# The end of a routing chain moved from SBUF to PSUM, in a fused recurrence and mixture-of-experts layer on eight cores

**Trace summary.** One profiled execution on the slowest core, in us unless ns is written; L12 is line 12 of the kernel. 1 busy time (PEld: TensorE's weight loads), 2 busy tenths in 40 slices (PEclk: granted clock), 3 DMA queues, 4 the chain that ended last, 5 costly groups with the idle time before them and its releaser, 6 DMA issues.

```text
span 130.3 us, 1392 instructions; the slowest of 8 cores (126.5 to 130.3 us)
## 1 busy us (share of the span) xinstructions
PE 118.6 (91%) x424; PEld 78.5 (60%) x424; DVE 89.2 (68%) x162; ACT 52.3 (40%) x97; POOL 55.5 (43%) x63
## 2 busy tenths in 40 slices
PE   6989991079999999999999999999999999999991
PEld 2357880063666677676766667676767666676680
DVE  0686999969629444676657497998657676796622
ACT  3148998003331454445381633342441633331100
POOL 3448899953240321026049861167374361210000
PEclk9999999555599999999999999999999999999999
DMA  3999998000000703403405107000000000000002
GB/s 88 124 321 303 318 327 310 6 0 5 0 0 0 230 11 60 181 0 55 189 8 170 72 0 209 32 0 3 0 0 5 0 0 0 0 0 0 0 0 81
DMA packets 2842, 10.12 MB, mean 78 GB/s; under 512 B 315, under 2 KB 1043, under 8 KB 2835
## 3 DMA queue, kind: packets, MB, share of 16 engines
q1 hardware_dynamic: 2835, 10.04, 25.6%
HBM read 9.78 MB, written 0.26 MB: 77 GB/s over the span
## 4 chain that ended last, share of the span: by engine, by line
PE 79%; DVE 14%; DMA 3%; POOL 1%; issue 1%; ACT 0%; DVEq 0%
PE p_y L903 31%; PE p_u L870 7%; PE p_u L869 7%; PE p_u L868 7%; DVE weight L786 6%; PE p_g L869 6%; PE p_g L868 6%; PE p_g L870 6%; DMA x_in<-x_tok 3%; PE p_s L869 2%; PE p_s L870 2%; PE p_s L868 2%; DVE route L729 2%; POOL rstd L390 1%; DVE x_norm L661 1%; PE p_s L880 1%
## 5 line engine op out<-in xcount | busy, mean ns | idle before, releaser
L684 DVE TENSOR_TENSOR up_w<-p_u,weight_T 128x512 f32<-128x512 f32 x38 | 26.2, 690 | 27.3 <-PE p_u L870 23.8
L420 POOL TENSOR_TENSOR w_lo<-raw_w,w_hi 128x512 fp32r<-128x512 f32 x22 | 28.1, 1282 | 32.5 <-ACT w_hi L520 32.5
L903 PE MATMUL p_y<-hid,raw_w 128*128 128x512 f32 x80 | 41.0, 598 | 0.0
L543 ACT ACTIVATE p_g<-p_g 128x512 f32<-128x512 f32 x31 | 18.1, 583 | 45.0 <-PE p_g L870 45.0
L868 PE MATMUL p_g<-x_hi,w_hi 128*128 128x512 f32 x37 | 26.9, 726 | 0.0
L700 DVE TENSOR_TENSOR hid<-p_g,up_w 128x512 f32<-128x512 f32 x30 | 20.6, 688 | 0.8
L903 PEld LDWEIGHTS p_y<-hid,raw_w 128*128 128x128 f32 x80 | 15.3, 193 | 4.1 <-issue 1.0
L870 PE MATMUL p_u<-x_lo,w_hi 128*128 128x512 f32 x44 | 17.7, 403 | 0.0
L868 PE MATMUL p_u<-x_hi,w_hi 128*128 128x512 f32 x44 | 17.7, 403 | 0.0
L869 PE MATMUL p_u<-x_hi,w_lo 128*128 128x512 f32 x44 | 17.7, 401 | 0.0
L869 PE MATMUL p_g<-x_hi,w_lo 128*128 128x512 f32 x37 | 14.8, 400 | 0.0
(11 more groups left out here) (167 smaller groups left out, 144.9 us busy)
## 6 DMA issues: line engine op xcount, KB each, us to landing
raw_w<-routed SPq DMA_DIRECT2D x10, 768.0 KB, 6.7
raw_w<-routed SPq DMA_DIRECT2D x1, 512.0 KB, 6.6
x_in<-x_tok SPq DMA_DIRECT2D x2, 128.0 KB, 3.3
raw_w<-routed SPq DMA_DIRECT2D x1, 256.0 KB, 8.7
raw_lru<-lru_mats SPq DMA_DIRECT2D x1, 256.0 KB, 8.8
x_res<-x_feat SPq DMA_DIRECT2D x1, 256.0 KB, 12.5
y_feat<-early_up SPq DMA_DIRECT2D x2, 128.0 KB, 1.8
small_in<-small SPq DMA_DIRECT2D x1, 242.0 KB, 4.5
```

The source lines that it names most:

```text
L420: pool.tensor_tensor(block_part(b, 1), raw_block(b), block_part(b, 0).bitcast(F32), ALU.subtract).then_inc(w_lo_ready, 1)
L543: act.activation(early_silus[u][0:rows(u), :] if u < EARLY else gate, gate, ACT.Silu).then_inc(silu_ready, 1)
L684: dve.tensor_tensor(up_w[:, u % UP_RING, :], banks[UP_BANK[u]][:, :], weight_T[:, :], ALU.mult).then_inc(up_ready, 1)
L903: pe.matmul(p_y[:, :], full_down(u), hid_place(u), start=first, stop=last).then_inc(y_done, 1)
```

**Timings so far.**

| what | value |
| --- | --- |
| time, median of 3 runs | 131.43 us (131.14 to 132.0) |
| time of the profiled execution | 132.04 us |
| its span, slowest core | 130.3 us (cores: 126.5 to 130.3) |
| TensorE busy | 118.6 us, 91% of the span |
| VectorE busy | 89.2 us, 68% |
| ScalarE busy | 52.3 us, 40% |
| GpSimd busy | 55.5 us, 43% |
| reciprocal of the sums, 128x4 | 0.18 us |
| TensorE waits in all for `weight` | 6.8 us, one wait |
| next longest wait of TensorE | 1.2 us, at the start |

**Reference program.**

```python
def _route(x, gate_w, gate_bias):
    scores = sigmoid(x @ gate_w.T)                         # T x 64
    scores_for_choice = scores + gate_bias[None, :]
    grp = scores_for_choice.reshape(T, 8, 8)
    group_scores = sum(top_k(grp, 2)[0], axis=-1)
    _, gidx = top_k(group_scores, 4)                       # 4 of 8 groups
    masked = where(emask > 0, scores_for_choice, 0.0)
    _, topk_idx = top_k(masked, 8)                         # 8 of 64 experts
    topk_w = take_along_axis(scores, topk_idx, axis=1)
    topk_w = topk_w / (sum(topk_w, axis=-1, keepdims=True) + 1e-20)
    topk_w = topk_w * 2.5
    ...

xn = _layernorm(x)
expert_out = vmap(lambda g, u, d: (silu(xn @ g.T) * (xn @ u.T)) @ d.T)(Wg, Wu, Wd)
x = x + recurrence(xn) + einsum('eth,te->th', expert_out, rw) + shared_mlp(xn)
```

**Change tried.** The masked scores and the chosen scores are written over `choice` in the PSUM bank `p_s`; the sum of the chosen scores is written over the first columns of `scores` there. Epsilon was the 65th column of `chosen_eps` in SBUF and so part of the sum; now it is added by a step of its own, in PSUM. The reciprocal stays in SBUF. The last multiply so reads `chosen` from PSUM and `w_inv` from SBUF. One memset of GpSimd goes.

```diff
+         "... chosen", "chosen_sum", "sum_eps", "sum_inv", "weight"]
...
-        chosen_eps = sb("chosen_eps", [P, SUB, E + 1])
...
-        sums = sb("sums", [P, 2, SUB])
+        sums = sb("sums", [P, SUB])
...
-        masked, masked_zero, struck = part(5), part(6), part(5)
-        chosen = chosen_eps[:, :, 0:E]
-        w_sum, w_inv = (sums[:, k, :] for k in range(2))
+        masked_zero, struck = part(6), part(5)
+        w_inv = sums[:, :]
...
         scores, choice = (p_s[:, k * SUB * E:(k + 1) * SUB * E] for k in range(2))
+        masked, w_sum = choice, scores[:, 0:SUB]
+        chosen = choice.rearrange("p (s e) -> p s e", e=E)
...
-            pool.memset(group_list[:, :, NG:LISTED], ABOVE_ALL)
-            pool.memset(chosen_eps[:, :, E:E + 1], WEIGHT_EPS).then_inc(filled, 1)
+            pool.memset(group_list[:, :, NG:LISTED], ABOVE_ALL).then_inc(filled, 1)
...
-            step(dve.tensor_reduce(w_sum, chosen_eps[:, :, :], AX.X, ALU.add))
+            step(dve.tensor_reduce(w_sum, chosen, AX.X, ALU.add))
             done("chosen_sum")
+            step(dve.tensor_scalar(w_sum, w_sum, WEIGHT_EPS, None, ALU.add))
+            done("sum_eps")
             step(dve.reciprocal(w_inv, w_sum))
             done("sum_inv")
             step(dve.tensor_tensor(weight[:, :, :, :], chosen.unsqueeze(3).to_broadcast([P, SUB, E, R]),
```

More of the change, by code:

```diff
@@ L43 @@
 ROUTE = ["choice", "pair_max", "quad_max", "group_max", "group_second", "group_score", "best_groups",
-         "groups_struck", "masked", "masked_zero", "top8", "struck", "chosen", "chosen_sum", "sum_inv", "weight"]
+         "groups_struck", "masked", "masked_zero", "top8", "struck", "chosen", "chosen_sum", "sum_eps", "sum_inv", "weight"]
 ANGLE = ["angle", "turns", "whole_turns", "less_a", "less_b", "clamped", "size"]
```

**Outcome.** Change in run time: -3.1%.

The changed kernel takes 126.94 us (126.81 to 127.93, 4 runs) against 131.55 us (131.14 to 132.0) before: ratio 0.9685, 95% interval 0.96 to 0.977. It is 4.6 us faster. The forecast was 122.9 us with a range of 120.2 to 126.2 us, so the direction was right and the gain was forecast at nearly twice its size. The profiled execution took 127.0 us, with spans from 121.5 us (core 5) to 125.2 us (core 1).

The account below looks back on a forecast made before the run. The prediction took TensorE, busy for 91% of the span, to set the kernel's end. Idle time of 6.8 us and 4.5 us of clock gave 11.3 us, less 2.8 us: 131.4 - 8.5 = 122.9 us, range 120.2 to 126.2.

Parts of the forecast that it names:

- The 8.31 us are a wait for GpSimd, not work: Multiply making `weight`, before the four transposes: both operands in SBUF, it waits for GpSimd; from PSUM about 0.7 us.
- The strongest rival: At that multiply: the 8.31 us belong to the doubly broadcast pattern and stay; +0.4 us, 131.8 us; within 1%: 0.03.
- The added step and PSUM cost up to 0.4 us: Before the multiply: epsilon's extra step (0.2 us) and PSUM may add 0.4 us; weights at 19.5 us, TensorE free at 19.97.
- 6.8 us of idle time go, and at a steady clock another 4.5 us: TensorE at the transposes: the whole idle time goes; the 9.6 us worked after it at clock 0.53 become 5.1 us.
- The products of units 5 to 7 wait about 1.1 us apiece, so 2.8 us come back: VectorE products reading SBUF alone may each wait for GpSimd, delaying unit 8's product and TensorE's bank for unit 11.
- If those products starve as the old multiply did and the clock falls again: Case for the products of units 5 to 7 and TensorE's clock: the gain shrinks to some 5 us.

**Why the gain was forecast at nearly twice its size.**

The main cause of the 4.6 us: before, the multiply that makes the routing weights had both operands in SBUF and was held up by GpSimd, which worked on SBUF without a pause; it took 8.31 us, and TensorE stood idle for 6.8 us. With one operand in PSUM it takes 0.69 us and the idle time is gone. With that one operand put back into SBUF the kernel took 131.5 us again, all of the time before; with the old operands and GpSimd held back until the weights were there instead, the multiply took 0.69 us and the kernel 128.3 us. The gain is as small as 4.6 us because another VectorE operation with both operands in SBUF took the old multiply's place: the product of unit 5 (silu times weighted up projection) took 4.78 us, TensorE then stood idle for 3.1 us, and its clock fell again.

Point by point:

- The 8.31 us are a wait for GpSimd, not work, and the multiply takes about 0.7 us from PSUM: right, 0.69 us measured. The Trainium skill states, in "SBUF — State Buffer", section "Who interferes with whom", that a VectorE instruction with two SBUF inputs contends with a GpSimd instruction that reads SBUF, and that one with at most one SBUF input does not (outside its two-port modes). The traces agree: 8.31 against 0.69 us.
- The strongest rival, that the doubly broadcast pattern is slow in itself, is refuted by the 0.69 us that the old multiply took from SBUF with GpSimd held back.
- The added step and PSUM cost up to 0.4 us, and it is hidden: right. The step for epsilon took 0.17 us, and the weights were there at 19.2 us, TensorE at 19.83.
- 6.8 us of idle time go, and at a steady clock another 4.5 us, 11.3 us together: right as what the removal of the waits is worth. The changed kernel with GpSimd also held back until the product of unit 7 was done, where TensorE has no such wait and the mean clock is at least 0.998 on every core, took 120.49 us, 11.1 us less than the 131.55 of before. In the changed kernel itself the clock did not stay up.
- The products of units 5 to 7 wait about 1.1 us apiece, so 2.8 us come back: **this step failed**, and with it the whole forecast. About 6 us came back on the slowest core. Two things were wrong in it. First, the size of the hold-up: the product of unit 5 took 4.78 us instead of 0.69, that of unit 6 1.06 us, that of unit 7 its bare 0.69. The 1.1 us came from a place where GpSimd had one operation to do and then itself had to wait; here it had a row of ready ones, as during the old multiply. Second, the clock: the sum put no lower clock behind the new wait. On the slowest core it cost 2.9 us, by a core of the same execution that kept full clock.
- TensorE's new wait itself, before the gate of unit 11, came out near the 2.8 us, at 3.1 us. That is luck: one hold-up of 4.1 us and one of 0.4 stood behind it, not three of 1.1, and three of 1.1 us would have been 3.3; how 2.8 came of them was not worked out.
- If those products starve as the old multiply did and the clock falls again, the gain shrinks to some 5 us: this is what happened. It stood beside the sum, not in it, and the range ended 0.7 us below the measured time.

The account, on the slowest cores, from the moment at which TensorE was ready for the transposes to the end, over the same 350 matmul instructions:

| kernel | stretch, us | TensorE busy | idle |
| --- | --- | --- | --- |
| before | 110.33 | 100.75 | 9.58 |
| changed | 105.37 | 99.57 | 5.80 |
| changed, GpSimd held back until the product of unit 7 is done | 99.22 | 96.41 | 2.81 |

The last kernel ran at full clock (1.00), so its busy time is the measure for the others. By it the lower clock cost 4.3 us before and 3.2 us after the change, 1.2 us less (unrounded). The idle time is 3.8 us less: 6.8 us went and 3.0 us came. Together these are the 5.0 us between the two stretches. Removing the second hold-up as well took off the last terms: 6.2 us of the stretch, and 6.45 us of the kernel's time, from 126.94 to 120.49 us.

The clock's part is also shown within one execution of the changed kernel. Two cores waited alike, 3.1 and 3.0 us, and had the same idle time in all. On one the granted clock read 0.54 on average over 34 to 40 us, and it took 105.4 us from the transposes on; on the other it stayed at 1.00, and it took 102.5 us. The Trainium skill, in "TensorE: Matmul & The Clock Gate", Part 1 on the clock gate, says that the gate has two states, half and full rate, and that activity releases it. The trace agrees: the slower core read 0.50 from 35 to 37 us and 1.00 from 40 us on, after TensorE had worked without a pause. Why one core escaped while seven did not isn't settled; in two of the other three executions one core kept a mean clock of 1.000 too, each time another one.

**What to carry to other kernels.**

If a VectorE operation lasts many times longer than the same shape does elsewhere in the trace, with GpSimd busy beside it, suspect a wait. Here either of two things freed it: one operand in PSUM, or a pause in GpSimd's queue. When such a hold-up goes, list every other VectorE operation with two SBUF operands downstream and ask what GpSimd will have ready at its new time. In these traces the hold-up went with the ready work in GpSimd's queue: 1.76 us in all where there was one operation, 4.78 us where there was a row of them. And price a new TensorE wait of some 3 us with the stretch at half clock that can follow it, as the same trace prices it.

**What the runs showed of the hardware that was not expected.**

GpSimd does not let VectorE in at every boundary between two of its operations. The old multiply started in the second of GpSimd's five products and sat through that one, three more, a power and two low parts, 8.31 us. It was let in before the next operation, the low part of the recurrence matrices, behind which GpSimd had to wait 2.5 us for ScalarE (kernel before, core 7):

```profile
23.68 2.47 POOL L420 TENSOR_TENSOR w_lo<-raw_w,w_hi 128x512 fp32r<-128x512 f32 x2
26.11 1.70 POOL L425 TENSOR_TENSOR lru_w_lo<-raw_lru,lru_w_hi 128x512 fp32r<-128x512 f32 x1
...
35.06 1.26 POOL L420 TENSOR_TENSOR w_lo<-raw_w,w_hi 128x512 fp32r<-128x512 f32 x1 [3.43 <-ACT w_hi L520]
```

The last of these rows shows that GpSimd stood idle again behind the single low part at 30.37 us, the one that held a product up by 1.1 us.

In two kernels the product of unit 5 met GpSimd at the same point, 0.76 us after its low parts of blocks 6 and 7 had begun. In the changed kernel, where more ready work followed them, it took 4.78 us. Where GpSimd's next operation behind them had to wait for a semaphore, VectorE came in between the two blocks and took 1.06 us. In these runs VectorE came in one or two operations ahead of a place where GpSimd itself had to wait. In the changed kernel this was a wait for its own last result (core 1; the second of these two operations of `gamma` needs the first):

```profile
30.16 0.63 POOL L410 TENSOR_SCALAR cols<-cols 128x1 f32<-128x1 f32 x1
...
30.87 0.23 POOL L412 TENSOR_SCALAR cols<-cols 128x1 f32<-128x1 f32 x1
```

What exactly decides it was not tried.

When VectorE did come in, it was GpSimd that waited: in the changed kernel the pair of low parts between which the product got its turn took 2.95 us instead of 2.53, and in the kernel before the low part of the recurrence matrices took 1.70 us instead of 1.26.
